# Gate and up as seven block products in a stage of their own, the head projections between the units of attention

**Profiler page.** How to read it: one execution, slowest core, us unless ns; L and a number is a source line. 1 busy time by engine, 2 the same in 40 slices (tenths; PEclk the granted TensorE clock), 3 DMA queues, 4 the chain that set the end, 5 groups by cost and what they waited for, 6 DMA issues and landing times.

```text
span 3842.0 us, 63854 instructions; the slowest of 8 cores (3785.0 to 3842.0 us)
## 1 busy us (share of the span) xinstructions
PE 3633.3 (95%) x22288; PEld 1891.9 (49%) x22288; DVE 1876.7 (49%) x3624; ACT 1190.6 (31%) x1584; POOL 1062.3 (28%) x1537
## 2 busy tenths in 40 slices
PE   6999999998899999999999999999998889899999
PEld 3444455554455555555555555555554334344444
DVE  5555322323466666656666665665665133323233
ACT  4444111112344444434444444443443100001000
POOL 2222210112244454344434443444342200000000
PEclk9999889999999999999999999999999999999999
DMA  9443443347988899799898998899799887996576
GB/s 233 141 126 98 119 128 117 117 116 199 159 149 139 145 160 151 134 139 160 142 137 145 152 155 139 135 158 142 142 140 140 188 227 206 227 256 207 173 200 200
DMA packets 802696, 609.47 MB, mean 159 GB/s; under 512 B 640208, under 2 KB 693584, under 8 KB 797776
## 3 DMA queue, kind: packets, MB, share of 16 engines
q1 hardware_dynamic: 676480, 316.41, 40.5%
q0 software_dynamic: 98544, 210.31, 30.2%
q10 hardware_dynamic: 27360, 78.66, 6.8%
HBM read 429.54 MB, written 124.78 MB: 144 GB/s over the span
## 4 chain that ended last, share of the span: by engine, by line
PE 84%; DMA 10%; DVE 2%; ACT 1%; issue 1%; SPq 1%; ACTq 0%; POOL 0%; DVEq 0%; POOLq 0%
PE ps_g L1195 15%; PE ps_u L1195 15%; PE bk L1488 12%; PE ps_o L1180 6%; PE ps_s L1160 6%; PE ps_s L1163 6%; PE ps_mm L448 5%; PE ps_p L826 4%; DMA pt<-pp 4%; PE bk L1506 4%; DMA ar<-hscr 3%; PE ps_p L838 3%; PE ps_p L831 3%; PE ps_kv L448 3%; PE ps_r L810 2%; DMA uw<-hscr 2%
## 5 line engine op out<-in xcount | busy, mean ns | idle before, releaser
L1271 ACT ACTIVATE pp<-ps_s,bia,scq 128x1024 bf16<-128x1024 f32 (+3 forms) x640 | 688.1, 1076 | 1030.7 <-DVE bia L1219 550.8
L1213 DVE TENSOR_REDUCE nmx<-ps_s 128x1 f32<-128x1024 f32 (+3 forms) x640 | 678.6, 1060 | 560.4 <-PE ps_s L1163 339.9
L1195 PE MATMUL ps_g<-xc,gw 128*128 128x512 bf16 x2816 | 639.4, 380 | 0.9 <-DMA uw<-upP 0.9
L1195 PE MATMUL ps_u<-xc,uw 128*128 128x512 bf16 x2816 | 639.4, 380 | 0.0
L1160 PE MATMUL ps_s<-hd 128*128 128x512 bf16 (+3 forms) x1280 | 343.5, 350 | 76.7 <-ACT pp L1271 74.8
L1195 PEld LDWEIGHTS ps_g<-xc,gw 128*128 128x128 bf16 x2816 | 269.1, 98 | 294.4 <-issue 5.3
L1195 PEld LDWEIGHTS ps_u<-xc,uw 128*128 128x128 bf16 x2816 | 269.2, 98 | 293.3 <-issue 4.1
L1106 POOL TENSOR_SCALAR ost<-oacc,linv 128x128 bf16<-128x128 f32 x256 | 154.8, 605 | 850.2 <-DVE linv L1236 846.5
L1180 PE MATMUL ps_o<-hd,pt 128*128 128x129 bf16 x4352 | 359.0, 221 | 5.6 <-DMA pt<-pp 4.2
L1163 PE MATMUL ps_s<-kro,hd 128*128 128x512 bf16 (+3 forms) x1280 | 344.4, 351 | 0.0
L1180 PEld LDWEIGHTS ps_o<-hd,pt 128*128 128x128 bf16 x4352 | 294.8, 98 | 97.8 <-issue 9.5
(11 more groups left out here) (156 smaller groups left out, 4262.5 us busy)
## 6 DMA issues: line engine op xcount, KB each, us to landing
ar<-hscr SPq DMA_DIRECT2D x92, 512.0 KB, 8.0
hscr<-b POOLq DMA_DIRECT2D x132, 256.0 KB, 4.4
xb<-xk ACTq DMA_DIRECT2D x32, 1024.0 KB, 6.5
oc<-oscr SPq DMA_DIRECT2D x64, 512.0 KB, 8.1
gw<-gateP POOLq DMA_DIRECT2D x176, 128.0 KB, 6.3
uw<-upP POOLq DMA_DIRECT2D x176, 128.0 KB, 6.8
vscr<-stv SPq DMA_DIRECT2D x64, 264.0 KB, 2.3
hd<-vscr POOLq DMA_DIRECT2D x128, 132.0 KB, 4.9
```

The lines of the kernel that those rows point to most:

```text
L1195: mm = e.matmul(bk[:], W[:, dc * 128:(dc + 1) * 128], xc[hf][:, dc * 512:(dc + 1) * 512], start=(dc == 0), stop=(dc == NDC - 1))
L1213: e.tensor_reduce(nmx[n % 8][:], r3(ps_s[n % 2][:], 2)[:, :, 0:w], AX.XY, ALU.max, negate=True)._wait_ge(sc_done, n + 1).then_inc(max_set, 1)
L1271: e.activation(r3(pp[n % NP][:, 0:2 * w], 2), r3(ps_s[n % 2][:], 2)[:, :, 0:w], AF.Exp, bias=bia[n % 8][:], scale=scq[:, i:i + 1])._wait_g ...
```

**Starting point.**

| what | value |
|---|---|
| time, median of 3 runs | 3832.97 us (3828.95 to 3845.21) |
| profiled execution, span of its slowest core | 3842.0 us |
| PE busy | 3633.3 us (95%) |
| DVE, ACT, POOL busy | 1876.7, 1190.6, 1062.3 us |
| chain that ended last | PE 84%, DMA 10%, DVE 2% |
| PE idle before the scores, waiting for ACT's exponential | 74.8 us, 31 waits, longest 16.1 us |
| scores, products with the values | 1280 + 1280, 4352 matmuls |
| gate and up | 2816 + 2816 matmuls of 512 columns |
| projections of the heads: q, k, v, rotary q | 768, 512, 2048, 384 matmuls |

**Reference program.**

```python
xn = _layernorm(x)                                   # x: (4, 4096, 2048)
q_c = _rms_norm(xn @ wq_down.T, q_norm_w)            # 1536
q_nope = (q_c @ wq_up.T).reshape(bs, seq_len, 16, 128)
q_pe = _apply_rope((q_c @ wq_rope.T).reshape(bs, seq_len, 16, 64), cos, sin)
kv_c = _rms_norm(xn @ wkv_down.T, kv_norm_w)         # 512
kv_up = (kv_c @ wkv_up.T).reshape(bs, seq_len, 16, 256)
k_nope, v = kv_up[..., :128], kv_up[..., 128:]
k_rope = _apply_rope(xn @ wk_rope.T, cos, sin)       # one for all heads
scores = jnp.einsum('bqhd,bkhd->bhqk', q, k) * scale # q, k: nope and rope joined
probs = jax.nn.softmax(jnp.where(causal, scores, -jnp.inf), axis=-1)
s = jnp.einsum('bhqk,bkhd->bqhd', probs, v).reshape(bs, seq_len, 2048) @ wo.T
g = jnp.einsum('th,ih->ti', xn, gate_w) * gate_s     # 5632
u = jnp.einsum('th,ih->ti', xn, up_w) * up_s
f = jnp.einsum('ti,hi->th', jax.nn.silu(g) * u, down_w) * down_s
return x + s * jax.nn.silu(f)
```

**Change tried.** The second stage is gone. Its projections are cut into pieces of 512 columns; head h+1 is projected between the units of head h, piece by piece in one PSUM bank that ScalarE copies straight into the SBUF tile of the head, so queries, keys and values no longer pass through HBM. Scores have three PSUM buffers for two, the product with the values one for two. The maximum and its scaling become one `tensor_scalar` with `accum_out`, which also writes a tile that nobody reads. Gate and up follow in a stage of their own, as seven products of half the contraction (8 matmuls each) for four output blocks; VectorE adds the products and makes the sums of the weights and of x. All SBUF tiles get fixed addresses. The diff is cut to its core.

```diff
-ps_s = [ps(f"ps_s{i}", [128, 1024], F32) for i in range(2)]
-ps_o = [ps(f"ps_o{i}", [128, 512], F32) for i in range(2)]
+ps_s = [ps(f"ps_s{i}", [128, 1024], F32) for i in range(3)]
+ps_o = ps("ps_o", [128, 512], F32)
+ps_p = ps("ps_p", [128, 512], F32)
...
+def head_pieces(h, r):
+    q = [("q", h, c) for c in range(4)]
+    rot = [] if r is None else [("rot", r, 0), ("rot", r, 1)]
+    return q + rot + [(k, h, c) for k in "kv" for c in range(8)]
+FIRST = [("rot", r, z) for r in range(4) for z in range(2)] + head_pieces(0, None)
+WINDOW = {h: head_pieces(h + 1, h + 4 if h < 12 else None) for h in range(NH - 1)}
+ATOMS = lambda p: 3 if p[0] in ("q", "rot") else 1
+BANKS = [ps_p[:]] + [ps_s[j][:, z * 512:(z + 1) * 512] for j in range(3) for z in range(2)]
...
+    for h in range(NH):
+        atoms = [(p, a) for p in WINDOW[h] for a in range(ATOMS(p))]
+        total = sum(product_time(n) for n in range(h * PER_H, (h + 1) * PER_H))
...
+        for n in range(n0, n0 + PER_H):
             ev.append(("S", n))
+            if n >= LAG:
+                pv(ev, later, n)
+            ev += later.pop(n, [])
             done += product_time(n)
+            due = min(len(atoms), -(-len(atoms) * done * 20 // (total * 19)))
+            while put < due:
+                p, a = atoms[put]
+                ev.append(("atom", p, a))
+                if a == ATOMS(p) - 1:
+                    ev.append(("evac", p))
...
+    for n in range(NU, NU + LAG + 8):
+        if n < NU + LAG:
+            ev.append(("G", n - NU))
+            pv(ev, later, n)
...
+NQT = 2 * NHC
+ORDER = ("P1", "P6", "P2", "P7", "P5", "P4", "P3")
+PRODUCTS = [(qt, p, w) for qt in range(NQT) for p in ORDER for w in range(2)]
+GB = [{"a": ps_p[:], "b": ps_s[1][:, 0:512], "c": ps_s[2][:, 512:1024]},
+      {"a": ps_s[1][:, 512:1024], "b": ps_s[2][:, 0:512], "c": ps_s[0][:, 0:512]}]
+BANK_OF = {"P1": "a", "P2": "a", "P6": "b", "P7": "b", "P4": "b", "P5": "c", "P3": "c"}
+OUTS = ("C11", "C22", "C21", "C12")
...
+TILE_OF = {"C11": 0, "C12": 0, "C21": NHC, "C22": NHC}
+K_OF = {"C11": 0, "C12": 1, "C21": 2, "C22": 3}
...
+def sum_operands(q, k):
+    j, w = k // 2, k % 2
+    b, s_ = wb[q % 2][w], ws[q % 2][w]
+    a11, a12, a21, a22 = (b[:, z * 1024:(z + 1) * 1024] for z in range(4))
+    s2, s3, s4 = (s_[:, z * 1024:(z + 1) * 1024] for z in range(3))
+    return ((s3, a11, a21, ALU.subtract), (a21, a21, a22, ALU.add), (s2, a21, a11, ALU.subtract),
+            (s4, a12, s2, ALU.subtract))[j]
...
+    def product(no):
+        qt, p, w = PRODUCTS[no]
...
+        if p == "P1" and qt > 0:
+            g.wait_ge((tg_set, h_set)[w], 4 * qt - 3)
+        elif p == "P2":
+            g.wait_ge(keep_set, 2 * qt + w + 1)
+        elif p == "P6" and qt > 0:
+            g.wait_ge(mix_set, mixed(qt - 1, "C21", w))
+        elif p == "P7":
+            g.wait_ge(mix_set, mixed(qt, "u2", w))
+        elif p == "P4":
+            g.wait_ge(mix_set, mixed(qt, "u3", w))
+        elif p == "P5" and qt > 0:
+            g.wait_ge(mix_set, mixed(qt - 1, "C12", w))
+        elif p == "P3":
+            g.wait_ge(mix_set, mixed(qt, "C22", w))
+        bk_, W, R = GB[w][BANK_OF[p]], left(q, w, p), X[t][RIGHT_OF[p]]
+        for d in range(8):
+            mm = e.matmul(bk_, W[:, d * 128:(d + 1) * 128], R[:, d * 512:(d + 1) * 512],
+                          start=(d == 0 and p in ("P1", "P6", "P5")), stop=(d == 7), skip_group_check=True)
+        mm.then_inc(gmm, 1)
+
...
-            if n >= 2:
-                g.wait_ge(act_done, EXP[n - 2])
-            P = r3(ps_s[n % 2][:], 2)
+            if n >= 3:
+                g.wait_ge(act_done, EXP[n - 3])
+            P = r3(ps_s[n % 3][:], 2)
...
-            g.wait_ge(merged, n - 1)
+            g.wait_ge(merged, n)
...
-        elif ev_[0] in ("G", "U"):
-            u = ev_[1]
-            i, hf = u // 4, u % 4
...
-            for dc in range(NDC):
-                mm = e.matmul(bk[:], W[:, dc * 128:(dc + 1) * 128], xc[hf][:, dc * 512:(dc + 1) * 512],
-                              start=(dc == 0), stop=(dc == NDC - 1))
-            mm.then_inc(gu_mm, 1)
+        elif ev_[0] == "G":
+            product(ev_[1])
+    for no in range(LAG, len(PRODUCTS)):
+        product(no)
...
-            e.tensor_reduce(nmx[n % 8][:], r3(ps_s[n % 2][:], 2)[:, :, 0:w], AX.XY, ALU.max,
-                            negate=True)._wait_ge(sc_done, n + 1).then_inc(max_set, 1)
-            if s_ == 0:
-                b = e.tensor_scalar(bia[n % 8][:], nmx[n % 8][:], scq[:, i:i + 1], None,
-                                    ALU.mult, ALU.bypass)
-            else:
-                b = e.tensor_scalar(bia[n % 8][:], nmx[n % 8][:], scq[:, i:i + 1],
-                                    bia[(n - 1) % 8][:], ALU.mult, ALU.min)
-            b._wait_ge(max_set, n + 1).then_inc(bia_set, 1)
+            g.wait_ge(bia_set, n)
+            e.tensor_scalar(r3(dump[:, 0:2 * w], 2), r3(ps_s[n % 3][:], 2)[:, :, 0:w], nscq[:, i:i + 1],
+                            None if s_ == 0 else bia[(n - 1) % 8][:], ALU.mult, ALU.min,
+                            accum_out=bia[n % 8][:])._wait_ge(sc_done, n + 1).then_inc(bia_set, 1)
...
+    def mix(qt, name, w, out_, kept):
+        b = GB[w][{"u2": "b", "u3": "b", "C21": "b", "C22": "c", "C12": "c"}[name]]
+        p = {"u2": "P6", "u3": "P7", "C21": "P4", "C22": "P5", "C12": "P3"}[name]
+        g.wait_ge(keep_set, 2 * qt + w + 1)
+        g.wait_ge(mix_set, mixed(qt, {"u2": "u2", "u3": "u2", "C21": "u3", "C22": "u3", "C12": "C22"}[name], w)
+                  - (1 if name == "u2" else 0))
+        g.wait_ge(gmm, GM[qt, p, w])
+        e.tensor_tensor(out_[:], b, kept[:], ALU.add).then_inc(mix_set, 1)
+
+    def finish(qt, j):
+        o = 4 * qt + j
+        name = OUTS[j]
+        q, t = qt // 2, qt % 2
+        i = q + TILE_OF[name]
+        gate = GB[0]["a"] if j == 0 else {"C22": u3, "C21": k1, "C12": u2}[name][0][:]
+        up = GB[1]["a"] if j == 0 else {"C22": u3, "C21": k1, "C12": u2}[name][1][:]
+        g.wait_ge(th_set, o + 1)
+        g.wait_ge(h_set, o - 1)
+        e.scalar_tensor_tensor(tg[o % 2][:], th[o % 2][:], 1.0, gate, ALU.add, ALU.mult).then_inc(tg_set, 1)
...
+        e.scalar_tensor_tensor(hst[hslot(q, k)][:, t * 512:(t + 1) * 512], up, gu[:, i:i + 1], tg[o % 2][:],
+                               ALU.mult, ALU.mult).then_inc(h_set, 1)
...
+    def evacuate(p):
+        kind, h, c = p
+        bk_ = place(p)
+        g.wait_ge(piece_mm, PNO[p])
+        if kind == "q":
+            e.activation(qn[h % 2][:, c * 512:(c + 1) * 512], bk_, AF.Copy).then_inc(act_copy, 1)
+        elif kind == "k":
+            e.activation(kk[h % 2][:, c * 512:(c + 1) * 512], bk_, AF.Copy).then_inc(act_copy, 1)
+        else:
+            e.activation(r3(vv[h % 2], 32)[:, 4 * c:4 * c + 4, 0:128], r3(bk_, 4), AF.Copy).then_inc(act_copy, 1)
```

More of the change, by code:

```diff
@@ L139 @@
 ENGINES = 5
-IORD = [i + z * NHC for i in range(NHC) for z in range(2)]
 A11, A12, A22, S1, S2, S3, S4 = range(7)
+BASE, SPACE = 16512, 212832
 def build():
@@ new lines, in at, with row @@
+        def at(name, off, cols, dtype):
+            assert off % 32 == 0 and off + cols * (4 if dtype is F32 else 2) <= SPACE, name
+            return nc.alloc_sbuf_tensor_at(name, [128, cols], dtype, offset=BASE + off)
+        def row(name, off, count, cols, dtype):
+            step = -(-cols * (4 if dtype is F32 else 2) // 32) * 32
+            return [at(f"{name}{i}", off + i * step, cols, dtype) for i in range(count)]
+        i16 = at("i16", 0, 128, BF16)
+        ones = at("ones", 256, 128, F32)
@@ L187, in build @@
+        mask = at("mask_s", 768, 256, BF16)
+        scq = at("scq", 1280, NB, F32)
+        nscq = at("nscq", 1344, NB, F32)
+        gs, us, gh, gu = (at(n, 1408 + 192 * k, NIC, F32) for k, n in enumerate(("gs_s", "us_s", "gh", "gu")))
+        kro = at("kro", 2176, S, BF16)
+        qraw = at("qraw", 163680, NRQ * OWN, BF16)
+        wqr = at("wqr", 114528, NRQ * 256, BF16)
+        wup = row("wup", 120672, 2, 20 * 128, BF16)
         stage_done = sem("stage_done")
+        wqr_in, wup_in = sems("b_wqr_in", 4), sems("b_wup_in", 2)
@@ new lines, in build @@
+            xb = row("xb", 114528, 3, D, F32) + row("xbx", 139104, 2, D, F32)
+            wqd = row("wqda", 10368, 2, 3 * D, BF16) + row("wqdb", 139104, 2, 3 * D, BF16)
+            wkvd = at("wkvd_s", 34944, NDC * KVR, BF16)
+            wkr = at("wkr_s", 51328, NDC * 128, BF16)
+            xn = row("xn", 55424, 2, D, BF16) + row("xnx", 155488, 2, D, BF16)
+            xt = row("xt", 63616, 2, NDC * 512, BF16)
+            sq = row("sq", 96384, 2, 512, F32)
+            acck = at("acck", 100480, 512, F32)
@@ new lines, in build @@
+            accq = at("accq", 102528, 512, F32)
+            cs = at("cs", 104576, 512, F32)
+            dg = at("dg", 106624, 512, F32)
+            kvst = at("kvst", 108672, NRKV * 512, BF16)
+            st6 = row("st6_", 112768, 2, 24, F32)
```

(197 more changed lines are left out.)

806 lines of the change are left out of this document (306 added, 500 removed).

**Forecast.** TensorE was taken to bound the changed stages: 1345 us units + 40 us first head's projections + 1118 us gate and up = 2503 against 2507; with old stalls credited, 3745 us, 88 less. Range 3640 to 3890 us.

**Outcome.** The edit cost 1.4% of the run time.

The change is slower by 1.35%. It takes 3879.5 and 3886.5 us in two runs, 3883 us in the mean, the kernel before 3831 us; the ratio is 1.0135 with a 95% interval of 1.0089 to 1.0181.

What follows compares the result with a forecast made beforehand.

Steps and rivals of the forecast that it cites:

- a credit of 84 us for old stalls: Projections, attention, gate and up: border losses and old stalls go, taking the forecast from 4 us less to 88 us less.
- the size of the wait at the bank: Attention with projections between units: TensorE waits at the pieces' one bank; 2.1 us a unit allowed against 1.92.
- so 160 us go: Gate and up: 704 of 5632 matmuls removed at 227 ns each, 160 us off TensorE's path.
- about 75 us of border losses and old stalls: Old stages: about 75 us go, among them transposes held up by the weights' traffic, now out of attention.
- part of my 2.1 us counts them twice: Attention units: the 2.1 us a unit already holds part of the border losses and old stalls.
- The sum itself: Changed stages: 1345 us units, 40 us first head's projections, 1118 us gate and up; 2503 us against 2507.
- 1230: Attention and projections: about 785 us plus 445 us of work for 640 units makes 1230 us.
- I put the unit at 2.1 us: Attention with projections between units: 2.1 us for each of 640 units, 1345 us.
- 1.92 us of pure work: Attention with projections: 1230 us over 640 units, 1.92 us a unit where there were 3.2.
- The base, 2507 us: Kernel before: projections 445 us and attention with gate and up 2062 us, together 2507 us.
- The first head's projections: Start of attention: 40 us of projections that nothing overlaps.
- The other side: Attention: maximum, exponential, copy and bank chain every unit, 2.4 us each, 190 us more, near 3930 us; slower 0.23.

**Why the prediction was wrong.**

The prediction was 3745 us, 88 us faster; the kernel became about 50 us slower. The main cause is the one PSUM bank through which all projections of a head pass, piece by piece, between the units of attention, emptied by ScalarE only behind the exponential of the same unit. TensorE waited 121 us for those copies in heads 0 to 14, the heads with pieces between their units. With nothing changed but ScalarE's order, the copy ahead of the exponential, these heads took 1224 us after 1358, and the kernel 3741.0 us, 142 us less than the change and 0.9755 of the kernel before. With three banks for the pieces and the order left alone it took 3771 to 3777 us.

Two steps of the prediction failed: a credit of 84 us for old stalls, which did not come, and, by less, the size of the wait at the bank.

- **"so 160 us go"**, from gate and up. Right, and a little better than forecast for the stage. I priced the 4928 matmuls left at 227 ns, a busy time over a count, 1118 us; they took 216 ns each, 1064 us, with 7 us of waits among them. At that pace the eighth that is gone is worth 152 us, an estimate. VectorE kept its additions behind them, as forecast.
- **"about 75 us of border losses and old stalls" go, and "part of my 2.1 us counts them twice".** This step failed, and it is the largest term of the miss. The sum itself gave 2503 us against 2507, 4 us less; this credit made it 88 us less. The 74.8 us of scores waiting for the exponential are gone, but other waits took their place. Beside those for copies they are 25 us at the bank of the products with the values, which has to be emptied by VectorE (1.3 us before, with two such banks; no run gives the second one back), 20 us where a piece of the rotated queries waits for VectorE to empty it, and 51.6 us for transposes in the last head, where the loads of gate and up came in. Even with the copy moved ahead of the exponential the sixteen heads keep 102 us of waits that are not for copies, where attention before had 81 us of waits. The stages that changed then took 119 us less than before (2476.5 against 2596 us), which is what the sum gives without its allowance for waiting and without the credit: 1230 + 40 + 1118 = 2388 against 2507. That it agrees to the microsecond is luck; that nothing of the credit is left is not. A credit that was read from waits of the old schedule was given to a schedule that makes its own.
- **"I put the unit at 2.1 us", against 1.92 us of pure work.** The prediction named the wait, "the key and value pieces use one bank, and ScalarE empties it only behind the exponential of the unit before", and allowed 0.18 us a unit, 115 us. The mechanism is right and the size too small: moving the copy took 134 us from heads 0 to 14. The allowance was taken from the busy time of single engines, all of which fit into 2 us. The wait is set by a sum in series. "The unit before" is, seen from the next piece, the unit in which the last piece was made, and its maximum can start only when its scores are complete: maximum (1344 + 83 ns), exponential (1204 ns), factor (285 ns), copy (587 ns), 3.5 us from the scores of a full unit to the empty bank. In one wait of usual length, of a unit without the factor, 3.2 us passed from the end of the scores (841.40 us) to the next piece (844.60 us); products with values, the piece and the next unit's scores filled 2.46 us of them, and TensorE stood for the other 0.74 us.
- **The last head** had no term of its own. It took 156 us, and 131 and 133 us in two runs with the same loads, the copy moved ahead in one and the maximum in two steps in the other. So some 25 us of the 142 us are hardly the copy's, and no run shows what they hang on.
- **The base, 2507 us.** The window that I took for the projections began at 500 us; the stage began at 428.7 and took 511.2 us on this core (485.8 on core 0), and attention with gate and up took 2084.6 us, not 2062. So the base was short by 89 us on this core, and with it the work that the sum built on: the 640 units took 1358 + 156 = 1514 us, 2.37 us each, 169 us more than the 1345 forecast, and only about half of that is a loss against the kernel before. That the units with the copy moved ahead took 1224 + 131 = 1355 us, close to the 1345, is luck: the 1345 hold 115 us for a wait that was then nearly gone. The first head's projections, whose work was already in the 1230, took 58 us, not 40. The down projection, left out of the sum, takes 820.8 us after 817.5.
- **The other side**, "maximum, exponential, copy and bank become the chain of every unit, 2.4 us a unit", near 3930 us, came nearest, at 2.37 us and 3883 us. But the chain held TensorE in 147 waits over 600 units, not in every one. Slower had a chance of 0.23.
- **The maximum in one instruction** had no term in the sum. With the two instructions put back heads 0 to 14 took 49 us more, and the kernel 3932.8 us: without this part the change would have lost about twice as much.

What would have told it before the run: write down, for the one buffer, everything that stands in the emptying engine's queue ahead of the emptying, and what that waits for, and add it in series; and give no credit for the waits of a schedule that goes without asking what the new one will wait for.

What stays open: of the 134 us in heads 0 to 14 the waits that the trace names are 109 us, and TensorE ran 31 us of these heads at its lower clock, 3 us with the copy moved, which is worth 14 us, an estimate; some 11 us are not accounted for.

**What to carry to other kernels.**

Work that fills an engine's gaps must not pass through a buffer whose release stands in another engine's queue behind the very thing that makes the gaps. Where an engine has two jobs, put the one that someone waits for and whose input is ready ahead of the one whose input is still being made; here that was one reordered list, worth 134 us in the heads that it touches. Price a single buffer by the serial time from its filling to its release, not by the busy time of the engine that empties it.

**What the runs showed of the hardware.**

- On VectorE, `tensor_scalar` with an accumulated minimum over 128x1024 floats of PSUM took 1344 ns and a read-out of 83 ns; `tensor_reduce` over the same took 1222 ns, and the 128x1 instruction behind it 273 ns. The fused form is the longer single pass and the shorter way to the result.
- TensorE's granted clock was 0.74 in the last head, where it was busy 86 of 156 us and stood up to 12.6 us for one transpose, and 0.96 in the same head with the loads moved away, busy 60 of 78 us. The two levels are 1.2 and 2.4 GHz, so the head with the loads ran about half of its time at the lower one. Behind a single wait of 2.01 us for a copy the granted clock was 0.62 for 4.5 us, and two matmuls of the scores took 1.04 us there and 0.59 us ahead of the wait.
- Transposes land later beside loads: in the last head, with the loads of gate and up, the transposes took a median of 6.5 us to land and up to 37.2 us, in heads 0 to 14 a median of 3.5 and at most 10.8 us; with the loads moved away the last head had 3.3 and at most 5.6 us. The page "Trainium Kernel Development and Optimization" of the Trainium skill, section "Key Constraints", says that transfers issued from the three queues run on the same 16 DMA engines and interleave; the last head agrees, 51.6 us of waits with the loads and 0.7 us without.
